# Two modulation rows summed on TensorE, the V row moved behind the keys' scores, and a zeroing transfer with its dimensions exchanged

### What does this kernel compute?

```python
mod = (_silu(c) @ wmod).reshape(4, 6, 1, -1)
sa, ca, ga, sb, cb, gb = (mod[:, i] for i in range(6))
ga = (2 * (ga >= 0) - 1) * jnp.maximum(jnp.abs(ga), 0.25)      # gb in the same way
h = _layernorm(x) * (1 + ca) + sa
x = x + ga * attn(h)          # K, V, Q projections; per token W -= LR * outer(g, k), out = W @ q + b
h = _layernorm(x) * (1 + cb) + sb
x = x + gb * ffn(h)           # shared gated FFN plus 8 experts, the top 2 for each token
```

### What was edited?

`sa` and `ca` are no longer accumulated on VectorE. For each tile of `wmod`, TensorE multiplies its 16 blocks of 128x128 (float32) by the tile's column of `silc` and accumulates into 16 columns of PSUM bank `U[0]`; the step `cols` reads these columns. The accumulation of the other four rows stays on VectorE (role 0) or GpSimd (role 1), with a semaphore of its own. The step `vrow` (16 matmuls, two ScalarE copies, and eight ScalarE casts of W0 to bf16) moves from before the transposes and scores of the first step to after `n` step 1. In the zeroing transfers the first and second dimensions are exchanged; the number, the bytes and the pieces of 8 KB stay.

```diff
-    out += [("vrow",), ("gr", 0), ("kt", 0, 0), ("gr", 1), ("kt", 0, 1)]
-    out += [("n", 0, 0), ("n", 0, 1), ("n", 0, 2), ("v", 0, 0, 0), ("v", 0, 0, 1)] + row(0, 0)
+    out += [("gr", 0), ("kt", 0, 0), ("gr", 1), ("kt", 0, 1)]
+    out += [("n", 0, 0), ("n", 0, 1), ("vrow",), ("n", 0, 2), ("v", 0, 0, 0), ("v", 0, 0, 1)] + row(0, 0)
...
+                    elif kind == "mod":
+                        for dt in (2 * arg[0], 2 * arg[0] + 1):
+                            if dt == 0:
+                                t.wait_ge(a_c, 1)
+                            t.wait_ge(ld_wm[dt % 3], 16 * (dt // 3 + 1))
+                            o = (dt % 3) * 2 * D
+                            for i in range(2 * DT):
+                                m = t.matmul(U[0][:, i:i + 1], wmb[:, o + i * P:o + (i + 1) * P], silc[:, dt:dt + 1],
+                                             start=(dt == 0 and i == 0), stop=(dt == DT - 1 and i == 2 * DT - 1))
+                            m.then_inc(p_mod, 1)
                     elif kind == "cols":
-                        for i in range(2 * DT):
-                            a_ = mod_sums(0)[i // DT]
-                            m = t.matmul(b[:, i:i + 1], a_[:, (i % DT) * P:(i % DT + 1) * P], ones_f[:, 0:1],
-                                         start=True, stop=True)
-                        m.then_inc(S["p_col"], 1)
...
-                        s_.dma_start(ap(d_hx, lo * D, [[step_ * D, ne], [ZR * D, n // ZR], [1, ZR * D]]),
-                                     ap(d_zero, 0, [[0, ne], [0, n // ZR], [1, ZR * D]])).then_inc(done, 16)
+                        s_.dma_start(ap(d_hx, lo * D, [[ZR * D, n // ZR], [step_ * D, ne], [1, ZR * D]]),
+                                     ap(d_zero, 0, [[0, n // ZR], [0, ne], [1, ZR * D]])).then_inc(done, 16)
...
-                g.wait_ge(v_mod, 2 * DT - 2)
+                g.wait_ge(p_mod, DT - 1)
                 w_cast(g, thV, d_thV, ld_thV)
...
         def load_mod(sy, dt):
             if dt >= 3:
-                sy.wait_ge(v_mod, 2 * (dt - 2))
+                sy.wait_ge(p_mod, dt - 2)
```

More of the change, by code:

```diff
@@ L216, in signals @@
         "bc": ["p_bc", "v_bc"], "vrow": ["p_vr", "p_vr", "a_vr", "a_vr", "v_thV"], "qcol": ["p_qc", "v_qc", "v_thQ"],
-        "cols": ["p_col", "v_col", "p_kc", "v_kc", "v_thK"],
+        "cols": ["v_col", "p_kc", "v_kc", "v_thK"],
     }.get(kind, [])
@@ L244, in place_banks @@
         elif kind == "cols":
-            uses = [[("v_col", 1)], [("v_kc", 1)]]
+            uses = [[("v_kc", 1)]]
         elif kind == "vrow":
@@ L337, in build_program @@
         st_out = sem("st_out")
-        p_xT, p_g2, p_u2, p_y = (sem("p_" + n) for n in ("xT", "gate", "up", "y"))
+        p_mod, p_xT, p_g2, p_u2, p_y = (sem("p_" + n) for n in ("mod", "xT", "gate", "up", "y"))
         a_own, a_c, a_init, a_W0, a_xT, a_g2 = (sem("a_" + n) for n in ("own", "c", "init", "W0", "xT", "gate"))
-        v_own, v_mod, v_flag, v_act, v_y, v_x3, v_z, v_out, v_clamp = (sem("v_" + n) for n in (
-            "own", "mod", "flag", "act", "y", "x3", "z", "out", "clamp"))
+        v_own, v_row, v_flag, v_act, v_y, v_x3, v_z, v_out, v_clamp = (sem("v_" + n) for n in (
+            "own", "row", "flag", "act", "y", "x3", "z", "out", "clamp"))
         g_set, g_own, g_row, g_clamp = sem("g_set"), sem("g_own"), sem("g_row"), sem("g_clamp")
@@ L558, in block_cols @@
                 return (lo - 4 * j) * P, (min(4 * j + 4, NG) - lo) * P
[L560 to L564, removed]
             def row_sums(row):
@@ L590, in tensor_prog @@
                         m.then_inc(S["p_x"], 1)
-                    elif kind == "cols":
-                        b, b2 = A[BANK[step, 0]], A[BANK[step, 1]]
-                        t.wait_ge(v_mod, 2 * DT)
-                        free_bank(t, step)
-                        for i in range(2 * DT):
-                            a_ = mod_sums(0)[i // DT]
-                            m = t.matmul(b[:, i:i + 1], a_[:, (i % DT) * P:(i % DT + 1) * P], ones_f[:, 0:1],
-                                         start=True, stop=True)
-                        m.then_inc(S["p_col"], 1)
+                    elif kind == "mod":
[8 more added lines that the diff above has]
+                            m.then_inc(p_mod, 1)
+                    elif kind == "cols":
+                        b = A[BANK[step, 0]]
                         t.wait_ge(ld_thK, 16)
                         t.wait_ge(S["v_col"], 1)
-                        free_bank(t, step, 1)
+                        free_bank(t, step)
                         for et in range(DT):
                             for dt in range(DT):
-                                m = t.matmul(b2[:, et:et + 1], thK[:, dt * D + et * P:dt * D + (et + 1) * P],
+                                m = t.matmul(b[:, et:et + 1], thK[:, dt * D + et * P:dt * D + (et + 1) * P],
                                              sa_b[:, dt:dt + 1], start=(dt == 0), stop=(dt == DT - 1))
@@ L633, in tensor_prog @@
                         else:
-                            t.wait_ge(v_mod, 2 * DT * (2 if row in (2, 5) else 3))
+                            t.wait_ge(v_row, 2 * DT * (1 if row in (2, 5) else 2))
                         free_bank(t, step)
@@ L974, in scalar_prog @@
                         if g == 4 and not NPRE:
-                            s_.wait_ge(v_mod, 4 * DT)
+                            s_.wait_ge(v_row, 2 * DT)
                         s_.copy(ap(hft[(g // 4) % 2], (g % 4) * P, [[DT * 512, P], [512, DT], [1, P]]),
@@ L1133, in vector_prog @@
                                         op0=ALU.subtract, op1=ALU.mult).then_inc(S["v_xn"], 1)
[L1134 to L1145, removed]
-                            else:
[L1147 to L1157, removed]
@@ new lines, in vector_prog @@
+                    elif kind == "row":
+                        n = DT * arg[0] + arg[1]
+                        if n == DT:
+                            v.wait_ge(st_gb, 16)
+                        v.wait_ge(ld_row[n % 2], 16 * (n // 2 + 1))
+                        stage, o = row_stage(n)
+                        if arg[1]:
+                            v.wait_ge(v_row, 2 * n)
+                        for i, a_ in enumerate(((ga_bc, cb_bc), (sb_bc, cb_bc))[arg[0]]):
+                            w = stage[:, o + i * D:o + (i + 1) * D]
+                            if arg[1] == 0:
+                                v.tensor_scalar_mul(a_[:, :], w, silc[:, 0:1]).then_inc(v_row, 1)
+                            else:
+                                v.scalar_tensor_tensor(a_[:, :], w, silc[:, arg[1]:arg[1] + 1], a_[:, :],
+                                                       op0=ALU.mult, op1=ALU.add).then_inc(v_row, 1)
@@ L1158, in vector_prog @@
                     elif kind == "cols":
-                        b, b2 = A[BANK[step, 0]], A[BANK[step, 1]]
-                        v.wait_ge(S["p_col"], 1)
+                        b, b2 = U[0], A[BANK[step, 0]]
+                        v.wait_ge(p_mod, DT)
                         v.tensor_copy(sa_b[:, :], b[:, 0:DT])
@@ L1496, in gpsimd_prog @@
                     g.wait_ge(a_c, 1)
-                    g.wait_ge(S["p_col"], 1)
+                    g.wait_ge(p_mod, DT)
                     used = {}
@@ L1626, in load_rows @@
                     if n >= 2:
-                        sy.wait_ge(v_mod, 2 * (DT + n - 1))
+                        sy.wait_ge(v_row, 2 * (n - 1))
                     if n == DT:
```

### Where does the old version spend its time?

The page is one execution under the profiler, slowest core; times in us unless marked ns, Lnnn a source line. Parts: engine busy times, 40 slices in busy tenths (PEclk is TensorE's granted clock), DMA queues, the critical chain, the costliest instruction groups (busy, mean ns, idle before and its releaser), DMA issues.

```text
span 1700.8 us, 22529 instructions; the slowest of 8 cores (1626.8 to 1700.8 us)
## 1 busy us (share of the span) xinstructions
PE 1386.9 (82%) x8207; PEld 758.8 (45%) x8207; DVE 697.4 (41%) x1173; ACT 394.3 (23%) x627; POOL 111.5 (7%) x119
## 2 busy tenths in 40 slices
PE   0578422661599899988979999999999999998997
PEld 0343210230244444455434446666666666543444
DVE  3446830140364565465433333222222222225775
ACT  1132210230244444344321112221122211010010
POOL 0000000000000100101110000000000000002330
PEclk9989766776799899999989999999999999998999
DMA  8964421121456445122939427489999998839562
GB/s 231 253 154 163 163 95 64 65 80 60 131 192 205 168 186 212 62 88 93 244 79 248 152 97 191 119 176 184 191 202 194 179 182 175 170 105 374 191 199 90
DMA packets 88475, 272.48 MB, mean 160 GB/s; under 512 B 7581, under 2 KB 7709, under 8 KB 81694
## 3 DMA queue, kind: packets, MB, share of 16 engines
q0 software_dynamic: 43568, 98.07, 30.6%
q1 hardware_dynamic: 34886, 124.55, 21.0%
q10 hardware_dynamic: 9896, 48.24, 7.7%
HBM read 277.14 MB, written 100.66 MB: 222 GB/s over the span
## 4 chain that ended last, share of the span: by engine, by line
PE 67%; DMA 8%; DVE 8%; issue 6%; ACTq 4%; another core or an unknown queue 3%; ACT 1%; POOL 1%; DVEq 0%; SPq 0%; POOLq 0%
PE u L911 10%; PE up L885 8%; PE gate L885 8%; PE prep L647 6%; PE gate L877 5%; PE up L877 5%; PE prep L911 5%; ACTq L986 4%; DMA xb<-x 3%; DMA ygb<-yx,sl 3%; PE u L809 2%; PE up L739 2%; PE gate L774 2%; PE up L774 2%
## 5 line engine op out<-in xcount | busy, mean ns | idle before, releaser
L1395 DVE TENSOR_TENSOR act<-up,sgb 128x640 bf16<-128x640 f32 x64 | 52.8, 825 | 224.9 <-PE up L885 224.9
L809 PE MATMUL u<-Gsb,Ktk 128*128 128x512 bf16 x256 | 70.8, 402 | 90.8 <-DVE WT L1268 90.7
L1065 ACT ACTIVATE sgb<-gate 128x512 bf16<-128x512 f32 (+1 forms) x80 | 44.4, 554 | 309.0 <-PE gate L877 302.8
L1392 DVE TENSOR_TENSOR act<-up,sgb 128x512 bf16<-128x512 f32 (+1 forms) x80 | 50.9, 637 | 149.2 <-PE up L877 140.9
L1067 ACT ACTIVATE sgb<-gate 128x640 bf16<-128x640 f32 x64 | 45.0, 703 | 250.6 <-PE gate L885 250.6
L647 PE MATMUL prep<-hft,s_thK 128*128 128x512 bf16 (+1 forms) x320 | 73.2, 382 | 35.3 <-ACT hft L976 31.5
L911 PE MATMUL u<-w1d,act 128*128 128x512 bf16 x408 | 95.2, 384 | 0.8 <-DVE tmpy L1403 0.8
L911 PE MATMUL u<-w0d,act 128*128 128x512 bf16 x408 | 95.1, 383 | 0.0
L1268 DVE TENSOR_TENSOR WT<-WT,u 128x512 f32<-128x512 f32 x128 | 81.7, 679 | 9.6 <-PE u L809 9.4
L1576 POOL DMA_INDIRECT hx<-h2m,sl x36 | 39.0, 1084 | 667.7 <-DVE sl L1375 378.1
L1035 ACT CAST Wbf<-WT 128x1024 bf16<-128x1024 f32 x64 | 66.4, 1038 | 61.2 <-issue 59.5
(11 more groups left out here) (238 smaller groups left out, 2340.7 us busy)
## 6 DMA issues: line engine op xcount, KB each, us to landing
hx<-zero ACTq DMA_DIRECT2D x4, 6656.0 KB
yx<-ring SPq DMA_DIRECT2D x40, 512.0 KB, 4.3
rowstg<-wmod SPq DMA_DIRECT2D x16, 1024.0 KB, 5.3
hx<-zero ACTq DMA_DIRECT2D x4, 2560.0 KB
hxb<-hx ACTq DMA_DIRECT2D x8, 1280.0 KB, 9.1
xb<-x SPq DMA_DIRECT2D x18, 512.0 KB, 6.2
x2b<-x SPq DMA_DIRECT2D x18, 512.0 KB, 6.4
x2s<-x2b SPq DMA_DIRECT2D x18, 512.0 KB, 6.8
```

The costliest lines, as they stand in the source:

```text
L809: m = t.matmul(U[jh][:, 0:512], Ktk[s % 2][:, cc * D + dt * P:cc * D + (dt + 1) * P], Gsb[:, cc * D + jh * 512:cc * D + (jh + 1) * 512], s ...
L1392: v.tensor_mul(act[k % 2][:, fj * ACW:fj * ACW + COLS[k]], R[2 + n % 2][:, 0:COLS[k]], sgb[n % 2][:, 0:COLS[k]]).then_inc(v_act, 1)
L1395: v.tensor_mul(ap(act[k % 2], fj * ACW, [[DT * ACW, P], [HC, 2], [1, HC]]), ap(up2, 0, [[1024, P], [512, 2], [1, HC]]), ap(sgb[n % 2], 0, ...
```

### What were the times without the change?

| | us |
|---|---|
| time, median of 3 runs | 1697.76 (1693.86 to 1698.08) |
| the profiled execution's own time | 1702.7 |
| its span (core 0, the slowest) | 1700.8 |
| core 0: PE busy | 1386.9 |
| core 0: DVE busy | 697.4 |
| core 0: ACT busy | 394.3 |

### What happened to the run time?

New time over old: 0.9723, so faster.

The changed kernel took 1649.37 us (median of 4 runs, 1644.39 to 1686.12) against 1695.81 us for the kernel before (4 runs, 1691.18 to 1698.08). The ratio is 0.9723, with a 95% interval of 0.9690 to 0.9757: 2.8% faster.

What follows compares the result with a forecast made beforehand. The slowest core sets the time: role 0, held by zeroing, would fall from 1700.8 to near 1560 us, leaving role 1 at 1637 minus 12 (7 sums, 5 V row), 1625, less 5 profiled-to-timed: 1620 us, range 1604 to 1640.

Steps and rivals of the forecast that it cites:

- The main cause of the gain: Role 0's zeroing transfers: exchanged dimensions remove ScalarE's standstills and the late landing, 130 to 147 us, ending near 1560.
- The reason given: Zeroing transfers: the outer dimension is dealt out to DMA engines; 2 means two engines carrying 2.6 MB, 160 uses all.
- That role 1 would then set the end: After role 0 drops near 1560 us, role 1, at 1637 us before, is slowest and only its prologue gains.
- the price of the sums on TensorE: Prologue sums of shift and scale: 0.22 us per new product, 3.5 us for a tile's sixteen.
- mostly hidden while the next tile is loaded: Prologue: the new products' 3.5 us per tile mostly overlap the loading of the next tile.
- the term of minus 7 us for role 1's prologue: 32 column-sum passes (6.97 us) and last VectorE sums (about 5 us) leave the path, new products mostly hidden: 7 us taken.
- The moved V row: Prologue: W0 casts (5.8 us) and vrow matmuls no longer stand before the scores but are only moved: 5 us gained.
- The strongest way to the other side: Dimension order does not matter, role 0 keeps its standstill, moved casts cancel the sums' gain: about 1698 us; no separate chance.
- minus 5 from the profiled to the timed execution: Whole kernel: the timed median lay 5 us under the profiled time, taking the forecast from 1625 to 1620.

### Why was the prediction right about role 0 and wrong about the time?

The prediction was 1620 us, in a range of 1604 to 1640; it came to 1649. The gain in role 0 was forecast with the right cause. The time missed because TensorE's new products made role 1 later by 14 us, where the prediction had it 7 us earlier.

**The main cause of the gain, forecast rightly.** Four waits in role 0, three standstills of ScalarE's queue of 29.7, 40.9 and 17.2 us and one of 59.1 us for the zeroing to land, add up to 147 us, and the prediction expected 130 to 147 of it back. With the exchanged dimensions alone role 0 went from a mean of 1691.4 to 1552.5 us, 139 us, and the time from a median of 1694.9 to 1632.2 us. With the old order put back into the changed kernel all three standstills were there again (31.5, 41.6 and 18.0 us at the issues) and it took 1714.5 us. The reason given, that an outer dimension of 2 confines a transfer to two DMA engines, is borne out: the zeroing kept 2.0 of 16 engines busy at 53 GB/s before, 12.9 at 238 GB/s after.

In the changed kernel role 0 fell by 119 us only, to a mean of 1572.5 us where the prediction had it near 1560. The prediction priced the sums on TensorE for role 1 alone. Role 0 pays for them too: its first K matmul starts at 88.3 us on core 0 instead of 72.4 with the sums put back on VectorE, and its mean over all counted runs is 15 us higher (1568.6 against 1553.4).

**That role 1 would then set the end** was right: 1636 to 1645 us against 1571 to 1575 for role 0.

**The step that failed: the price of the sums on TensorE.** The prediction took the kernel before's column sums, x32 in 6.97 us in the profile, as 32 products and got 0.22 us for one and 3.5 us for a tile. The source loops over 16 products there. A float32 matmul appears in the trace as two records, each with its own weight load, so one new product costs 0.42 us (13.55 us for the 32 of two tiles) and a tile 6.8 us, twice the estimate. The eight tiles fill TensorE for 54 us. The lines view of core 1 up to 90 us shows it, 256 records for 128 products (busy time and mean of one, the mean longer than the step since the records overlap):

```profile
L593 PE MATMUL u<-silc,wmb 128*128 128x1 f32 x256 | 55.1, 352 | 4.8 <-DMA wmb<-wmod 4.8
```

The second half of the mistake was "mostly hidden while the next tile is loaded". The sums stand in TensorE's order between the transposes of x, and the second pair starts only at 39 us, when the second tile of x is there. From 39 to 82 us three pairs run with only the transposes between them, and the loads no longer matter. So the term of minus 7 us for role 1's prologue was in truth plus 14: the first K matmul of core 1 starts at 87.95 us instead of 73.84. With the sums back on VectorE it starts at 73.61 us and the kernel takes 1631.6 us against 1648.5. With every second product of seven of the eight tiles left out K starts at 73.94 us and the kernel takes 1628.8 us. That is the main cause of the miss.

This last run shows that the assumed price would not have given the 7 us either. A tile took 3.4 us there from the second on, just what the prediction assumed, and K still started no earlier than in the kernel before, because TensorE waited 5.6 us for a tile of x. So the prediction also had the path wrong: with cheap products the arrival and normalization of x stand where the old sums stood.

**The moved V row, minus 5 us forecast, gave nothing.** This is the step of 16 matmuls that multiplies the shift into V's weights, with eight casts of W0. On top of the exchanged dimensions the kernel took 1632.2 us without the move and 1631.6 with it. The start of the transposes did come forward, but V's weights cannot be scaled before the V row has read them, so in the changed kernel the first V matmul now waits 4.7 us for the scaling. From the first K matmul to the first update of W core 1 took 57.4 us there, against 56.3 before. TensorE's granted clock was nearly the same over these stretches, 0.91 and 0.92 of full speed; in both it fell towards the lower of its two levels, 1.2 of 2.4 GHz, around a wait of TensorE (0.61 from 106 to 113 us before, 0.66 from 116 to 131 us after). The work was moved along a chain, not off it.

**The strongest way to the other side**, that the order of dimensions does not matter, did not come about.

With the failed terms put right the prediction's own sum holds: role 1 at 1637, plus 14 for the later K and nothing for the V row, minus 5 from the profiled to the timed execution, is 1646; measured were 1648.5 us.

### What carries over to other kernels?

Before pricing new matmuls by a row of the profile, divide the row's count by the count of the loop in the source: a float32 product was two records here, and its price the double of the row's mean step. When a transfer stalls its issuing queue, look at its outermost dimension and at the DMA share beside it; a share of 0.13 of 16 engines is two of them. Work moved to an engine that is idle for want of input is hidden only as far as that input keeps it waiting; ask what the engine waits for next. Where roles differ, price a change for each role by itself: the faster role's loss shows only when the slower one has gained.

### What did the runs show of the hardware that was not expected?

- ScalarE's queue stands still at the issue of a transfer while earlier ones are in flight on two DMA engines: 31.6, 41.6 and 17.9 us for 2.6 MB each, in role 0. In role 1, with 2.1 MB each and 41 to 52 us between the first four issues, none took over 1.2 us before the change either. At the 53 GB/s measured in role 0, 2.1 MB take 40 us (an estimate), so there each is about through when the next is issued. So here the standstill came with both, few engines and a backlog.
- A product of a float32 128x128 block with a single column costs 0.42 us. Its two weight loads fill the time: 256 of them, 333 ns each and overlapping, keep TensorE's load side busy for 55.1 us, as long as the products. A bfloat16 product of the same shape costs 0.029 us (64 in 1.86 us), about 15 times less. The Trainium skill, "TensorE: Matmul & The Clock Gate", section "Weight-path perf modes — Fast Weight Load (FWL) and DoubleRow", says that the fast weight load is off for float32; by this rule the trace's gap has the right sign, and no run here parts the two records from the slower load.
